# A three-layer decoder on eight cores: self-attention by float32 quadrants, re-ordered transfers and block order, a centring norm ahead of the last layer

## The chip, the cores and the metric

One Trainium2 chip, eight cores, one element of the batch on each core. Each core reads all weights for itself and nothing passes between cores. The metric is the device time in microseconds of the slowest core.

## The reference

Inputs per core: `x` and a context, both 128 rows of 512, float32. Each of three layers adds its result to its input and ends in a layer norm without gain or bias.

```
x = norm(x + self_attention(x))       # 32 query heads of 16, 8 key/value heads, rotary, causal, Wq/Wk/Wv/Wo
x = norm(x + cross_attention(x, ctx)) # 32 query heads of 128, 4 key/value heads;
                                      # 256 keys: 128 of the context and 128 of x
x = norm(x + ffn(x))                  # x @ base.T + base_b + 2 * sum over the 2 chosen of 8 experts of
                                      # weight_e * (x @ A_e.T) @ B_e.T, weights = softmax of the 2 largest gates
```

The matrices of self-attention are 512 wide, those of cross-attention are 512x4096 (queries), 512x512 (keys, values) and 4096x512 (output); the experts have rank 16.

## The kernel before

Every engine has a queue of its own, written out by hand, and waits on semaphores. Products are made in float32 accuracy in one of two ways. Where both operands are float32, TensorE makes the product in one instruction that appears as two records in the trace. Everywhere else each operand is split into a high part (`float32r`, a rounding copy) and a low part (the rest), and `passes` makes three `float32r` products: low by high, high by low, high by high.

**Weights.** `stream` holds 19 blocks of 512x512: keys (XK), values (XV), eight query blocks, eight output blocks, and BASE; LORA (expert matrices and gates) follows. Blocks come by SyncE's queue into a ring of four `raw` slots; block n waits until POOL has finished block n-4 (`w_split`). Each block is four pieces of 128x512. The high part of a piece (`wh`) is copied by ScalarE (`weights_high`, L636), for ten early pieces by VectorE (`weight_high`, L875); the low part (`wl`) of all 78 pieces is made by POOL (L307), in order of the blocks. `q_block(b)` and `o_block(b)` give the place of query block b and output block b in that order. `wh` and `wl` have six slots.

**Self-attention** goes by eight waves. Wave w takes four heads, one of each of four groups of key heads: `scores(w)` is one masking product (L391) and two `float32r` products of 512 columns (L394) against keys laid in blocks (`kt`: high and low in 32 rows for each head). `negated_maximum` (VectorE, L881), `exponentials` (ScalarE, L674, four instructions of 128 columns each with a sum read out), `normalize` (VectorE, L887 and L888), `transpose_probs` (TensorE, L314), `probs_copy` (ScalarE), `weigh_values` (TensorE, L422, four float32 products of 128 columns, the values of one head zero-padded to 128 columns), `attn_copy`, and `project_out` (L433). The projections are `project_kv` (L346) and `project_q` (L355), `rope_k` and `rope_q` follow on VectorE. `warm_up` (L338) puts bfloat16 products of the constant 1.0 where TensorE would be idle: ten at the start, six ahead of the transposes of the last layer. While `layer_norm` runs, TensorE makes `project_values(0)`; `project_keys(0)`, the keys of the context, is made between the first waves.

**Cross-attention** goes by 16 steps u of two heads (NU). In step u the queue of TensorE holds: `cross_scores(u + 1)`, `cross_transpose(u)`, half of a query block (`project_queries`, only for u < 12), `cross_out(u - 1)` (six products of 512 columns), `cross_values(u)` (six of 256). VectorE's part of a step is `split_out(u - 1)` (L967, L841), `cross_max(u + 1)` (L946), `cross_pt_low(u)`, `cross_norm(u + 1)` (L953, L955); ScalarE's is `cross_pt_high(u)`, `cross_exp(u + 1)` (L730), then four weight pieces. The sum of the outputs is kept in one bank (XY), to which x is added by a product with the identity (L596).

**Last layer.** After `layer_norm(1)` TensorE transposes x, ScalarE and VectorE split it, and TensorE makes the gates and low products (AGB, 136 columns), then the base matrix in halves of 256 columns (FFB), all in three passes. VectorE picks the two experts (L1031 to L1043) meanwhile, and `statistics(2)` and the last scaling end the kernel.

## Time and profile before

| | us |
|---|---|
| median of 3 runs | 149.14 (148.68 to 151.21) |
| profiled execution, its own time | 149.67 |
| span of its slowest core (first to last instruction) | 147.8 |
| spans of the eight cores | 146.4 to 147.8 |
| TensorE / weight loads / VectorE / ScalarE / POOL busy, share of the span | 94 / 75 / 64 / 70 / 70 % |

The profiled execution lies 0.53 us above the median and 1.87 us above its own span. Busy shares are averages over stages with different limits, so the stages have to be read one by one.

### The profile page before, as it was taken

How to read it: one execution, taken by the hardware profiler on the slowest of the kernel's cores; microseconds unless marked ns; L12 is line 12 of the kernel's file. 1: busy time of each engine (PE TensorE's matmuls, PEld its weight loads, DVE VectorE, ACT ScalarE, POOL GpSimd, SP SyncE). 2: the span in 40 equal slices, each digit the busy share in tenths (PEclk: the TensorE clock that was granted, in tenths of full speed). 3: DMA queues.
4: the chain of work that ended last, by engine and by line, in shares of the span. 5: the costliest groups of instructions: out<-in, count | busy, mean ns of one | idle time of the engine just before them, and what ended most of it. 6: DMA issues, size and time to landing. Idle time of an engine off the chain costs nothing.

```text
span 147.8 us, 2413 instructions; the slowest of 8 cores (146.4 to 147.8 us)
## 1 busy us (share of the span) xinstructions
PE 138.5 (94%) x779; PEld 111.6 (75%) x779; DVE 94.6 (64%) x226; ACT 104.0 (70%) x275; POOL 103.9 (70%) x92
## 2 busy tenths in 40 slices
PE   7869989999999999999999999999999999899960
PEld 2348567988666888989988998899988977654940
DVE  0333899996172336787768667686677688728552
ACT  3003999999739949999798788887987874412821
POOL 7403297655997995899999999999999998000000
PEclk9987999999999999999999999999999999999997
DMA  6898999936085284353673477357560000000001
GB/s 140 179 317 238 417 357 321 319 104 246 0 284 171 117 284 148 137 195 113 264 270 113 186 288 239 117 211 284 211 221 6 0 0 7 0 0 0 0 0 71
DMA packets 4766, 24.31 MB, mean 164 GB/s; under 512 B 657, under 2 KB 913, under 8 KB 2322
## 3 DMA queue, kind: packets, MB, share of 16 engines
q1 hardware_dynamic: 4610, 24.03, 47.3%
q8 instruction: 6, 0.10, 0.3%
q10 hardware_dynamic: 144, 0.13, 0.2%
q14 instruction: 6, 0.05, 0.1%
HBM read 23.89 MB, written 0.26 MB: 163 GB/s over the span
## 4 chain that ended last, share of the span: by engine, by line
PE 77%; DVE 10%; DMA 5%; ACT 3%; issue 2%; SPq 1%; ACTq 0%
PE bank L323 52%; PE bank L314 11%; PE bank L422 5%; DMA wq<-in_wq 5%; PE bank L355 2%; PE bank L433 2%; PE bank L394 2%; DVE stats L900 2%; ACT kt L636 1%; PE bank L391 1%; DVE wh L875 1%; DVE smax L881 1%; DVE x L915 1%; DVE xol L841 1%; PE bank L611 1%
## 5 line engine op out<-in xcount | busy, mean ns | idle before, releaser
L307 POOL TENSOR_TENSOR wl<-raw,wh 128x512 fp32r<-128x512 f32 x78 | 98.2, 1316 | 12.7 <-ACT wh L636 6.7
L636 ACT ACTIVATE wh<-raw 128x512 fp32r<-128x512 f32 x68 | 37.7, 632 | 0.0
L323 PE MATMUL bank<-wh,xtl 128*128 128x512 f32 (+2 forms) x52 | 20.7, 398 | 0.2 <-DVE xtl L841 0.2
L323 PE MATMUL bank<-wh,xth 128*128 128x512 f32 (+2 forms) x52 | 19.1, 367 | 0.0
L323 PE MATMUL bank<-wl,xth 128*128 128x512 f32 (+2 forms) x52 | 19.1, 367 | 0.0
L636 ACT ACTIVATE xpth<-bank 128x512 fp32r<-128x512 f32 x16 | 9.6, 600 | 12.9 <-PE bank L314 12.9
L730 ACT ACTIVATE bank<-bank,xmax 128x256 f32<-128x256 f32 x32 | 14.3, 447 | 0.3 <-DVE xmax L946 0.3
L955 DVE TENSOR_SCALAR xp<-bank,xsum 128x256 f32<-128x256 f32 x32 | 14.0, 480 | 0.6
L946 DVE TENSOR_REDUCE xmax<-bank 128x2 f32<-128x512 f32 x16 | 11.0, 686 | 3.8 <-PE bank L323 3.8
L967 DVE CAST xoh<-bank 128x256 fp32r<-128x256 f32 x16 | 6.8, 422 | 10.3 <-PE bank L323 10.3
L323 PE MATMUL bank<-wh,xol 128*128 128x512 f32 x32 | 13.0, 406 | 0.2
L841 DVE TENSOR_TENSOR xptl<-bank,xpth 128x512 fp32r<-128x512 f32 x16 | 11.0, 688 | 3.1 <-ACT xpth L636 3.0
L323 PE MATMUL bank<-wl,xoh 128*128 128x512 f32 x32 | 12.5, 391 | 0.0
L323 PE MATMUL bank<-wh,xoh 128*128 128x512 f32 x32 | 12.5, 391 | 0.0
L323 PEld LDWEIGHTS bank<-wh,xtl 128*128 128x128 f32 x52 | 9.9, 190 | 1.8 <-DVE xtl L841 0.7
L323 PEld LDWEIGHTS bank<-wh,xth 128*128 128x128 f32 x52 | 9.8, 188 | 1.8
L674 ACT ACTIVATE bank<-bank,smax 128x128 f32<-128x128 f32 x32 | 11.0, 347 | 0.0
L323 PEld LDWEIGHTS bank<-wl,xth 128*128 128x128 f32 x52 | 9.8, 189 | 1.1
L314 PE MATMUL bank<-ident,xp 128*128 128x128 f32 x64 | 9.7, 274 | 0.3 <-DVE xp L955 0.3
L323 PE MATMUL bank<-kh,xql 128*128 128x256 f32 x32 | 9.5, 297 | 0.0
L323 PE MATMUL bank<-xpth,vl 128*128 128x256 f32 x32 | 9.3, 289 | 0.1
L323 PE MATMUL bank<-kh,xqh 128*128 128x256 f32 x32 | 9.1, 283 | 0.0
(136 smaller groups left out, 306.3 us busy)
## 6 DMA issues: line engine op xcount, KB each, us to landing
raw<-in_stream SPq DMA_DIRECT2D x18, 1024.0 KB, 6.0
raw<-in_stream SPq DMA_DIRECT2D x2, 512.0 KB, 10.6
wo<-in_wo SPq DMA_DIRECT2D x1, 1024.0 KB, 14.8
raw<-in_lora SPq DMA_DIRECT2D x1, 528.0 KB, 4.3
wkv<-in_wkv SPq DMA_DIRECT2D x2, 256.0 KB, 4.8
wq<-in_wq SPq DMA_DIRECT2D x2, 256.0 KB, 7.2
wq<-in_wq SPq DMA_DIRECT2D x1, 512.0 KB, 8.1
xt<-in_xt SPq DMA_DIRECT2D x1, 256.0 KB, 3.0
```

Of the source, the lines that this page charges most:

```text
L307: pool.tensor_tensor(piece(wl, n, j), piece(raw, n, j), piece(wh, n, j).bitcast(F32), ALU.subtract).then_inc(w_split, 1)
L314: last = pe.transpose(dst[:, j * P:(j + 1) * P], s, ident[:])
L323: mm = pe.matmul(o, l, r, start=(first and i == 0), stop=(last and i == len(ops) - 1), skip_group_check=True)
L355: mm = pe.matmul(QB[a][:, 0:D // 2], xt[:, c, :], wq[:, a, c, :], start=(c == 0), stop=(c == C - 1))
L422: mm = pe.matmul(AT[j // 2][:, 0:T], vpad[:, GH * a + j, VPAD - h * HD:VPAD - h * HD + P], pt[:, w % 2, j, :], start=(h == 0), stop=(h == ...
L636: return act.activation(o, i, ACT.Copy, scale=scale)
L674: last = act.activation(s, s, ACT.Exp, bias=smax[:, g % 3, i:i + 1], accum_out=rsum[:, g % 3, 0, i:i + 1])
L730: last = act.activation(s, s, ACT.Exp, bias=xmax[:, u % 2, j:j + 1], accum_out=xsum[:, u % 2, 0, j:j + 1])
L841: return dve.tensor_tensor(o, whole, high.bitcast(F32), ALU.subtract)
L946: dve.tensor_reduce(xmax[:, u % 2, :], XS[u % 2][:, :].rearrange("p (j k) -> p j k", j=2), AX_X, ALU.max, negate=True).then_inc(xmax_set, 1)
L955: last = dve.tensor_scalar(xp[:, u % 2, j, :], XS[u % 2][:, j * KEYS:(j + 1) * KEYS], xsum[:, u % 2, 1, j:j + 1], None, ALU.mult)
L967: link(dve.tensor_copy(xoh[:, u % 2], XO[:, 0:2 * T]))
```

## The change

- **Self-attention in float32.** A wave is now one key head and its four query heads. Keys and queries are kept in float32, without a split. `scores` takes 32 rows (`QUAD`) of the operands for each wave, and four waves go to four groups of rows of the array and four banks (`SC` has four). The exponentials are written to SBUF without a sum; the sums come from products with a block of ones (`onepad`), made like the products with the values by `by_quadrant`: 32 columns of the array each, four groups of columns after one another. `attn_normalized` divides afterwards.
- **Transfers.** Query weights by halves and keys come first; the second half of the queries, the values and everything behind them in SyncE's queue wait until the earlier ones have landed. `x` is no longer loaded apart (`add_x` transposes the transposed x by a product with the identity).
- **Splits.** The high parts of the context and of XK and XV are made by POOL, none by VectorE; BASE and LORA are not split.
- **Keys by halves, and context products in the norm.** Keys are rotated, transposed and copied in two halves. `project_keys(0)` moves behind `project_out(3)`, beside the first norm.
- **Cross-attention.** `cross_values` and `cross_out` use the high part first and wait for the low part later. Steps 7 to 11 do half of a `cross_out` less, and steps 12 to 15 make them up (`OUT_HALVES`, in halves of a `cross_out`); query blocks come one place earlier in the order, output blocks one later.
- **Centring norm.** The second norm only subtracts the mean; the last layer works on the centred rows, the skip is added to the diagonal of BASE by POOL, the bias is multiplied by the deviation (three rows), the difference of the gates by its inverse, and the last norm's epsilon by the variance. All products of the last layer but the bias are single float32 ones.


The diff, cut to what is spoken of here:

```diff
 def q_block(b):
-    return 2 + b if b < 2 else 2 * b + 1
+    return 2 + b if b < 3 else 2 * b
...
 def o_block(b):
-    return 4 + 2 * b if b < QBLOCKS - 1 else 2 + 2 * QBLOCKS - 1
+    return 5 + 2 * b if b < QBLOCKS - 2 else 2 + QBLOCKS + b
...
+OUT_SLOTS = 4
+OUT_HALVES = [0] + [2] * 6 + [1] * 5 + [3] * 3 + [2]
...
+            def query_weights(a, half):
+                chunks = slice(half * C // 2, (half + 1) * C // 2)
+                sp.dma_start(wq[:, a, chunks, :], sa_wq[a, :, chunks, :]).then_inc(wq_in[2 * a + half], 16)
...
             sp.dma_start(xt[:], xt_in).then_inc(xt_landed, 16)
...
+            query_weights(0, 0)
             sp.dma_start(consts[:], table).then_inc(consts_in, 16)
...
-            sp.dma_start(wq[:, 1], sa_wq[1]).then_inc(wq_in[2], 16)
+            query_weights(0, 1)
+            sp.dma_start(wkv[:, :, 0:KD], sa_wkv[:, :, 0:KD]).then_inc(wk_in, 16)
...
+            sp.wait_ge(wq_in[0], 16)
+            query_weights(1, 0)
+            sp.wait_ge(wq_in[1], 16)
+            query_weights(1, 1)
+            sp.wait_ge(wk_in, 16)
+            sp.dma_start(wkv[:, :, KD:2 * KD], sa_wkv[:, :, KD:2 * KD]).then_inc(wv_in, 16)
             sp.dma_start(cx_raw[:], context).then_inc(cx_in, 16)
-            sp.dma_start(xin[:], x).then_inc(x_in, 16)
...
+                    sp.dma_start(wo[:], sa_wo).then_inc(wo_in, 16)
+                    sp.dma_start(raw[n][:, 0:C // 2, :], stream[n][:, 0:C // 2, :]).then_inc(first_values_in, 16)
+                    sp.dma_start(raw[n][:, C // 2:, :], stream[n][:, C // 2:, :]).then_inc(raw_in[n], 16)
...
+            pool.wait_ge(cx_in, 16)
+            pool.tensor_copy(cxh[:], cx_raw[:]).then_inc(cx_hi, 1)
...
+                if (n, j) in POOL_PIECES:
+                    if j < C // 2:
+                        pool.wait_ge(first_keys_in if n == XK else first_values_in, 16)
+                    else:
+                        pool.wait_ge(raw_in[n], 16)
+                    pool.tensor_copy(piece(wh, n, j), piece(raw, n, j)).then_inc(w_hi_pool, 1)
                 pool.wait_ge(*HIGH_SET(n, j))
                 pool.tensor_tensor(piece(wl, n, j), piece(raw, n, j), piece(wh, n, j).bitcast(F32),
                                    ALU.subtract).then_inc(w_split, 1)
...
+            def scores(half, slots):
+                pe.wait_ge(kt_copied, half + 1)
+                pe.wait_ge(qt_copied, half + 1)
+                for j in range(2):
+                    for r in slots:
+                        rows = slice(r * QUAD, (r + 1) * QUAD)
+                        mm = pe.matmul(SC[r][:, 2 * j * T:2 * (j + 1) * T], qt[rows, 2 * half + j, :], kt[rows, half, :],
+                                       start=False, stop=(j == 1), skip_group_check=True)
+                        if j == 1:
+                            mm.then_inc(s_ready, 1)
...
+            def by_quadrant(o, c, stationary):
+                for e in range(2):
+                    for quad in range(4):
+                        w, i = 2 * c + quad // 2, 2 * (quad % 2) + e
+                        mm = pe.matmul(o[quad * QUAD:(quad + 1) * QUAD, 0:T], stationary(w, (1 - e) * HD),
+                                       pt[:, w % 4, i, :], start=(e == 0), stop=(e == 1), skip_group_check=True)
+                return mm
+            def weigh_values(c):
...
             def cross_values(u):
                 g = u // 2 // BLOCK_G
-                pe.wait_ge(xpt_split, u + 1)
+                pe.wait_ge(xpt_hi, u + 1)
...
+                    ops += [(vl[:, s, g, :], xpth[:, u % 2, s, :]), (vh[:, s, g, :], xpth[:, u % 2, s, :])]
+                run(XO[:, 0:2 * T], ops, True, False)
+                pe.wait_ge(xpt_split, u + 1)
+                run(XO[:, 0:2 * T], [(vh[:, s, g, :], xptl[:, u % 2, s, :]) for s in range(2)], False, True)\
+                    .then_inc(xo_ready, 1)
...
+            def cross_out(u, heads=(0, 1)):
+                n, slot = o_block(u // 2), u % OUT_SLOTS
+                pe.wait_ge(xo_hi, u + 1)
                 if u % 2 == 0:
...
+                high, low = [], []
+                for j in heads:
...
+                    high += [(xoh[:, slot, cols], wl[n % SPLITS][:, h, :]), (xoh[:, slot, cols], wh[n % SPLITS][:, h, :])]
+                    low += [(xol[:, slot, cols], wh[n % SPLITS][:, h, :])]
+                run(XY[:], high, (u, heads[0]) == (0, 0), False)
+                pe.wait_ge(xo_split, u + 1)
+                mm = run(XY[:], low, False, (u, heads[-1]) == (NU - 1, 1))
...
             warm_up(WARM_START)
-            project_kv()
-            project_q(0)
             pe.wait_ge(made, 5)
-            transpose_k()
-            project_q(1)
+            masked(range(NS // 2 - 1))
+            project_q(0, (0, 1))
+            add_x((0, 1))
+            project_q(0, (2, 3))
+            add_x((2, 3))
+            project_k()
             transpose_q(0)
-            add_x()
-            scores(0)
-            scores(1)
+            project_q(1, (0,))
+            masked((NS // 2 - 1,))
+            transpose_k(0)
+            project_q(1, (1,))
+            scores(0, range(NS // 2))
+            transpose_k(1)
+            project_q(1, (2, 3))
+            project_v()
+            transpose_probs(0)
             transpose_q(1)
-            scores(2)
-            project_keys(0, (0, 1))
-            transpose_probs(0)
-            scores(3)
-            project_keys(0, (2, 3))
-            for w in range(1, NS):
-                transpose_probs(w)
-                if w + 3 < NS:
-                    scores(w + 3)
-                weigh_values(w - 1)
-                if w == NS - 2:
-                    project_out(0)
-            weigh_values(NS - 1)
+            transpose_probs(1)
+            masked((4, 5))
+            scores(1, (0, 1))
+            transpose_probs(2)
+            weigh_values(0)
+            transpose_probs(3)
+            masked((6, 7))
+            scores(1, (2, 3))
+            transpose_probs(4)
+            weigh_values(1)
+            transpose_probs(5)
+            project_out(0)
+            transpose_probs(6)
+            transpose_probs(7)
+            weigh_values(2)
+            weigh_values(3)
             project_out(1)
             project_out(2)
             project_out(3)
-            project_values(0, range(C - 1))
+            project_keys(0)
+            project_values(0, (0,))
+            transpose_x1()
+            project_values(0, (1, 2, 3))
+            project_keys(1)
             transpose_keys(0)
-            transpose_x1()
-            project_values(0, (C - 1,))
-            project_keys(1)
             project_queries(0)
             transpose_keys(1)
             project_values(1, (0,))
...
+                if u == NU - 1:
+                    cross_outs(2)
                 if u >= 1:
                     cross_transpose(u)
                 if b < QBLOCKS:
                     project_queries(b, (u % 2,))
-                if u >= 1:
-                    cross_out(u - 1)
+                cross_outs(OUT_HALVES[u])
                 cross_values(u)
...
-            cross_out(NU - 1)
...
+            cross_outs(2)
...
-                pe.wait_ge(x2_split, c // 2 + 1)
-                mm = run(AGB[:, 0:AG], passes(xth[:, c, :], xtl[:, c, :], gate_piece(wh, c), gate_piece(wl, c)),
-                         c == 0, c == C - 1)
+                if c % 2 == 0:
+                    pe.wait_ge(x2t_copied[c // 2], 1)
+                mm = pe.matmul(AGB[:, 0:AG], x2t[:, c, :], gate_rows(c), start=(c == 0), stop=(c == C - 1))
...
-                    run(FFB[a][:, 0:D // 2], passes(xth[:, c, :], xtl[:, c, :], piece(wh, BASE, c)[:, HALVES[a]],
-                                                    piece(wl, BASE, c)[:, HALVES[a]]),
-                        False, False)
-            pe.wait_ge(lw_split, 1)
+                    pe.matmul(FFB[a][:, 0:D // 2], x2t[:, c, :], base_rows(c)[:, HALVES[a]], start=(c == 0), stop=False,
+                              skip_group_check=True)
+            pe.wait_ge(std_set, 1)
+            pe.transpose(IDLE[0:BIAS_ROWS, 0:T], std_cols[:].bitcast(F32), ident[:]).then_inc(std_ready, 1)
+            pe.wait_ge(lw_copied, 1)
...
+                pe.matmul(FFB[a][:, 0:D // 2], lw[:], lora_rows()[:, HALVES[a]], start=False, stop=False,
+                          skip_group_check=True)
+            pe.wait_ge(std_copied, 1)
...
+            for a in range(2):
+                pe.matmul(FFB[a][:, 0:D // 2], std_rows[:], bias_rows[:, HALVES[a]], start=False, stop=True,
+                          skip_group_check=True).then_inc(ff_ready, 1)
...
                 act.wait_ge(max_set, g + 1)
-                if g >= 3:
-                    act.wait_ge(normed, g - 2)
+                if g >= 2:
+                    act.wait_ge(pt_ready, g - 1)
                 for i in range(GS):
-                    s = SC[g % 3][:, i * T:(i + 1) * T]
-                    last = act.activation(s, s, ACT.Exp, bias=smax[:, g % 3, i:i + 1], accum_out=rsum[:, g % 3, 0, i:i + 1])
+                    last = act.activation(probs[:, g % 2, i, :], SC[g % len(SC)][:, i * T:(i + 1) * T], ACT.Exp,
+                                          bias=smax[:, g % len(SC), i:i + 1])
...
+            probs_copy(0)
+            exponentials(2)
+            exponentials(3)
+            probs_copy(2)
+            exponentials(4)
+            exponentials(5)
+            probs_copy(4)
+            exponentials(6)
+            exponentials(7)
+            probs_copy(6)
+            probs_copy(7)
+            bring_table(ACT.Sqrt)
+            weights_high(4)
...
             deviation(0)
             weights_high(2)
+            keys_copy(0)
             rows_high(X1B, x1t_ready, x1_hi)
+            weights_high(2)
+            values_high(0)
             bring_table(ACT.Exp)
             weights_high(2)
-            values_high(0)
             keys_high(0)
             keys_copy(1)
-            weights_high(4)
+            weights_high(2)
             queries_copy(0)
             keys_high(1)
             queries_high(0)
+            weights_high(3)
             values_high(1)
-            weights_high(1)
+            weights_high(2)
             cross_exp(0)
...
+            def attn_normalized(c):
+                dve.wait_ge(sum_ready, c + 1)
+                if c < 2:
+                    dve.wait_ge(at_ready, c + 1)
+                link(dve.reciprocal(share_of[:, c % 2, :], SUM(c)))
                 dve.wait_ge(at_ready, c + 1)
-                dve.tensor_copy(attn_t[:, c, :], AT[c % 2][:, 0:T]).then_inc(at_copied, 1)
...
+            def centre(k, src, done):
+                moments(k, (src[:],))
+                for a in range(2):
+                    dve.tensor_scalar(x1[:, HALVES[a]], src[:, HALVES[a]], meanvar[:, k, 0:1], None, ALU.subtract)\
+                        .then_inc(done, 1)
...
-                dve.wait_ge(q_ready, a + 1)
-                rope_q(a)
+            rope_q(0)
+            dve.wait_ge(k_ready, 1)
+            rope_k(0)
+            rope_k(1)
...
-            attn_copy(2)
-            attn_copy(3)
+            rope_q(1)
+            values_in_blocks()
+            negated_maximum(2)
+            queries_scaled(1)
+            negated_maximum(3)
+            probs_copy(1)
+            negated_maximum(4)
+            negated_maximum(5)
+            attn_normalized(0)
+            probs_copy(3)
+            negated_maximum(6)
+            negated_maximum(7)
+            attn_normalized(1)
+            probs_copy(5)
+            attn_normalized(2)
+            attn_normalized(3)
             dve.wait_ge(proj_ready, 1)
...
             dve.wait_ge(xout_done, NU)
-            layer_norm(1, XY, x2_ready)
...
-            rows_low(X2B, x2_hi, x2_split)
+            centre(1, XY, x2_ready)
+            dve.wait_ge(x2t_ready, 2)
+            dve.tensor_copy(x2t[:, 2:4, :], X2B[1][:, 0:2 * T].rearrange("p (c n) -> p c n", c=2)).then_inc(x2t_copied[1], 1)
+            inverse_deviation(1, total=spread[:, 0:1])
             dve.wait_ge(ag_ready, 1)
```

## Rows read from the trace of the kernel before

**Rows 1.** Busy time by stage: us, PE, PEld, DVE, ACT, POOL (instructions), clock, DMA, GB/s
```profile
0.00:17.10 17.10, 14.57 (x44) 8.12 (x44) 6.31 (x19) 4.97 (x11) 5.79 (x14) 0.90 0.84 246
17.10:41.30 24.20, 23.70 (x145) 19.02 (x146) 18.12 (x40) 22.33 (x84) 17.75 (x14) 1.00 0.68 230
41.30:45.80 4.50, 4.10 (x21) 2.71 (x20) 3.66 (x11) 2.61 (x6) 4.50 (x5) 1.00 0.63 228
...
69.00:116.80 47.80, 47.80 (x298) 42.89 (x297) 34.31 (x75) 40.70 (x100) 47.80 (x39) 1.00 0.51 188
116.80:133.05 16.25, 15.53 (x86) 11.62 (x84) 11.40 (x25) 7.70 (x21) 8.41 (x7) 1.00 0.01 2
133.05:147.80 14.75, 9.57 (x61) 7.22 (x61) 8.31 (x33) 5.38 (x11) 0.00 (x0) 0.95 0.05 18
```

**Rows 2.** Chain that ended last, in order of time: start us, us, what
```profile
9.68 3.68 PE bank L355 x8
...
17.11 0.39 PE bank L391
...
25.64 0.89 PE bank L422 x8
...
38.72 2.59 PE bank L433 x6
...
45.79 5.86 PE bank L323 x24
...
102.10 0.44 PE bank L314 x4
...
111.78 0.44 PE bank L314 x4
```

**Rows 3.** The projections at the start, a window as in rows 1
```profile
9.60:13.40 3.80, 3.72 (x10) 2.90 (x11) 0.80 (x4) 0.63 (x1) 0.32 (x1) 0.55 0.88 231
```

**Rows 4.** ScalarE's timeline in one wave: start us, us, engine, line, operation
```profile
25.01 0.60 ACT L636 ACTIVATE pt<-bank 128x512 f32<-128x512 f32 x1
25.50 0.34 ACT L674 ACTIVATE bank<-bank,smax 128x128 f32<-128x128 f32 x1
25.75 0.20 ACT L674 ACTIVATION_READ_ACCUMULATOR bank<-bank,smax 128x1 f32 x1
25.84 0.34 ACT L674 ACTIVATE bank<-bank,smax 128x128 f32<-128x128 f32 x1
```

**Rows 5.** A group by line and shape: busy us, mean ns of one, idle before
```profile
L422 PEld LDWEIGHTS bank<-pt,vpad 128*128 128x128 f32 x64 | 8.1, 191 | 0.6 <-issue 0.3
```

**Rows 6.** POOL's timeline over the whole span
```profile
1.92 0.29 POOL L296 CAST identb<-ident 128x128 bf16<-128x128 f32 x1
...
13.08 1.27 POOL L304 TENSOR_TENSOR cxl<-cx_raw,cxh 128x512 fp32r<-128x512 f32 x1 [7.72 <-ACT cxh L636]
...
62.62 62.60 POOL L307 TENSOR_TENSOR wl<-raw,wh 128x512 fp32r<-128x512 f32 x50 [0.40 <-ACT wh L636]
```

**Rows 7.** VectorE's timeline: one rotation, two copies of high parts from SBUF to SBUF
```profile
13.40 0.42 DVE L850 TENSOR_TENSOR rot<-bank,consts 128x256 f32<-128x256 f32 x1 [2.93 <-PE bank L355]
...
22.11 1.33 DVE L875 CAST wh<-raw 128x512 fp32r<-128x512 f32 x1
...
24.77 0.42 DVE L875 CAST wh<-raw 128x512 fp32r<-128x512 f32 x1
```

**Rows 8.** DMA issues: count, KB of each, median us from issue to landing
```profile
raw<-in_stream SPq DMA_DIRECT2D x18, 1024.0 KB, 6.0
raw<-in_stream SPq DMA_DIRECT2D x2, 512.0 KB, 10.6
```

**Rows 9.** VectorE's timeline in the last stage: norms and final statistics
```profile
133.05 0.70 DVE L900 BATCH_NORM_STATS2 stats<-bank 128x6 f32<-128x512 f32 x1 [1.75 <-PE bank L323]
...
135.09 1.00 DVE L915 TENSOR_SCALAR x<-bank,meanvar,rms 128x256 f32<-128x256 f32 x2
...
142.54 0.78 DVE L900 BATCH_NORM_STATS2 stats<-bank 128x6 f32<-128x256 f32 x2 [0.71 <-PE bank L323]
```

517 lines of the change are left out of this document (258 added, 259 removed).

## The prediction, made before the changed kernel was run

> **What bounds the kernel now.** I read the cores first: their spans lie within 1.4 us, so any core stands for all. Then the stages [rows 1]: from 17.1 us to 116.8 TensorE is busy nearly all of the time, and from 69 to 116.8 POOL is as full as TensorE. At the start, in the norm (41.3 to 45.8) and in the last stage other things set the pace. Then the chain of waits [rows 2]: its pieces between 17.11 and 41.31 are nearly all TensorE's, so self-attention is bound by its products, though ScalarE is busy for 22.3 of the 24.2 us there and follows closely [rows 1]. Between 41.31 and 45.79 lies the norm, and from there TensorE's products run on in steps of 4.84 us (two steps: 102.10 to 111.78) [rows 2]. From 116.8 on the steps hold no query block; TensorE then has 15.53 us of work in 16.25 [rows 1]. The last stage has 9.6 us of TensorE in 14.75. So a gain must come from fewer products in self-attention, from holes in the last four steps, and from the last chain. Products within the steps are the same before and after.
>
> **Prices on TensorE.** A float32 product of 512 columns takes 0.86 us (two records; three products in 2.59) [rows 2], so one of 256 columns takes 0.43 and one of 128 takes 0.22, as `weigh_values` shows (four in 0.89) [rows 2]. A `float32r` product of 512 columns takes 0.24 (24 in 5.86), four transposes 0.44 [rows 2].
>
> **The open price: small tiles.** The new scores are 16 products of 256 columns on 32 rows; the new weighing is 64 products of 128 columns on 32 columns of the array, where there were 32. One after another that is 16 x 0.43 = 6.9 and 64 x 0.22 = 14.1 us. If the four groups run beside each other it is a quarter: 1.7 and 3.5. No row shows a small tile; these two are my ends. I take the lower one, because the four groups of rows read other partitions and write other banks, the four groups of columns write other partitions, and neither need each other's result; the other end is a rival. The queue changes between full and small tiles about 14 times. No row shows such a change either: at one end it costs nothing, at the other it shows one weight load (191 ns [rows 5]), 2.7 us in all; I take 0.9, nearer to nothing because today's changes from transposes to products show no hole.
>
> The Trainium skill speaks to this and partly against it: TensorE: Matmul & The Clock Gate, Packing small matmuls, has four row tiles at 3.07 times and three column tiles at 2.38 times, not four and three; TensorEngine Tiling (Array Packing), Key Properties, says that a change of tiling mode drains the engine. By these figures, an estimate from those pages, scores and weighing would be 2.2 and 5.9 us, and the whole kernel 138 us; this trace has no tile of either kind.
>
> **Part 1, the start.** Before, the first product of scores begins at 17.11 [rows 2]: the first queries start at 9.68, behind keys and values, and they run at a clock of 0.55 [rows 3], the lower level of 1.2 GHz. Now the query halves come right behind the transposed x and later transfers are held back, so I put the end of the first query projection at 8.5 (7.3 at the full clock, 9.9 at the lower one for all of it). Then the rotation of queries (four VectorE instructions, the longest 0.42 [rows 7]; 1.3), that of half of the keys (0.8), its transposes and copy (0.8): the scores begin at 11.4. Ends: 10.2 and 13. That is **5.7 us** earlier. Holding transfers has a price: everything behind the waits in SyncE's queue starts later by up to some 3 us, the context, XK, `wo` and XV; against that x (256 KB) is not loaded. I take these as even.
>
> **Part 2, the waves.** ScalarE's work for a wave was four exponentials at 0.34 and a copy at 0.5 [rows 4]. The next instruction after an exponential (25.50) begins at 25.75, so that without the read of the sum an exponential costs 0.25; I take that (ends 0.25 and 0.34). Eight waves: 32 x 0.25 = 8.0, and five of the copies at 0.5, 2.5; three copies move to VectorE. VectorE keeps the eight maxima, gets three copies and the divisions, and loses `normalize` and the copies of weights; it was busy for 18.1 of 24.2 us [rows 1] and stays below ScalarE. TensorE has 0.9 + 0.9 of scores, 3.5 of weighing, 3.5 of transposes, 3.5 of output, 2.8 of masks and rest projections: 15, less than before. So ScalarE sets the pace: scores and first maximum 1.6; ScalarE 10.5 plus 0.75 of holes, found by laying out the three queues one behind the other (one wait for the first transposes, one for the maximum of wave 6); then the last weighing 1.3 and three output products 2.6. Sum 16.75, with the changes of shape **17.65 against 24.2**, a gain of 6.55. Ends: 16.75 and 20.5 (exponentials at 0.34).
>
> **Part 3, the norm.** Before, 4.48 us pass from the last output product (41.31) to `project_keys(1)` (45.79) [rows 2], with 12 products inside. Now 12 products of `project_keys(0)` (2.8) and 3 (0.7) lie ahead of the transposes of x (0.9), 9 behind (2.1): 6.5. The norm itself (2.6) is hidden, so this gives back 2.0 of the 12.25: the products that stood among the waves are here now. `project_keys(1)` begins at 11.4 + 17.65 + 6.5 = 35.55, **10.2 us** earlier than 45.79.
>
> **Part 4, the steps.** Steps 0 to 11 cost the same. Steps 7 to 11 give 5 half outputs (0.7 each) to the steps 12 to 15. In these the work is 30 products of 512 columns (6.9), 42 of 256 (at 0.12, 5.0), 16 transposes (1.8) and the identity (0.9): 14.6 of 16.25. The postponed halves and the use of the high part first cover the holes: **1.6 us** (ends 0.8 and 1.7). The two more `xo` slots mean that no split waits for an output: output u-4 is always done.
>
> **Part 5, the last layer.** From the statistics at 133.05 to the first half of x took 2.6 us (135.09 + 0.56) [rows 9]; without the chain of small instructions it is 1.5. Copies take the place of high and low (0.45 less), the gates take 0.9 for 1.4. Against that the inverse deviation (1.05) now stands in VectorE's queue ahead of the choice of experts, and float32 base products take 3.4 for 2.8. Statistics began 6.9 us after the first half of x (142.54) [rows 9]; now 6.7. Sum **1.3 us** (0.5 to 2).
>
> **Part 6, what must keep up: POOL.** It makes one low part in 1.25 us (50 in 62.6) without a hole [rows 6], nearly TensorE's pace (4 pieces in a step of 4.84). It loses six pieces at the end, but in self-attention it makes 9 high parts and 9 low parts in its order, and every later piece stands behind them. A copy of 512 columns on POOL isn't in the trace; one of 128 took 0.29 [rows 6]. Ends 0.45 and 1.27 (the two-input one); I take 0.65, as most of the short one is fixed. A pair is then 2.0. Context until 14, XK first half landing at about 16 (10.6 us after its issue [rows 8]), four pairs until 24, XV until 32. Fifty pieces later, at 94.6, the first half of the last query block is ready; TensorE wants it at 107.4 - 10.2 - 2.1 (three halves postponed) = 95.1. So POOL is just in time, with 0.5 us to spare, only because that block comes one place earlier (5 us). The ring of four slots follows the same clock: block n lands 6.0 us after its issue [rows 8]. Each microsecond of lateness beyond that costs one. The small products for bias and diagonal at the end of POOL's queue have 10 us.
>
> One thing helps POOL: a high part copied by VectorE took 1.33 us beside a POOL piece and 0.42 without the overlap [rows 7]; such copies are gone. SBUF — State Buffer, Practical consequences, in the Trainium skill, says that copies in a two-port mode and POOL lock each other out; the trace agrees, and the sum would be the same without the rule.
>
> **Sum.** 149.67 (own time of the profiled execution; 1.87 over its span) - 10.2 - 1.6 - 1.3 = **136.6 us**. The median before is 149.14, 0.5 lower, which I leave alone.
>
> **Rivals.**
> 1. *Tiles run beside each other only in part.* Groups of rows one after another, columns not: TensorE's sum in the waves rises by 5.1 to 20.1 and takes the lead, 140. For it: no row shows two products at once; against it: different partitions and banks. The other way round, columns one after another: sum 25.5, projection ends at 37.8, total 145.
> 2. *POOL leads.* Copy at 1.1 and XV late by 1 us: its start into the blocks moves from 32 to about 36.5, 4 us beyond the slack: 140. For it: 47.80 of 47.80 us busy [rows 1]; against it: ScalarE's and POOL's holes at the start are larger than the extra work.
> 3. *Slower.* No tile overlaps another, and each record also shows part of its weight load. Without overlap alone, the total is 150.4, no change. A weight load takes 191 ns [rows 5]; if each of the 128 weighing records took that in place of 0.11, 10 us more: 161. It decides from 0.012 us per record on (160 records, 152.1 is 2% over the median). Against it: such loads are hidden today, where four products take 0.89.
> 4. *Nothing moves*: serial tiles with hidden loads, 150.4.
>
> **How the numbers follow.** A measurement of this kernel can tell 2% from no change. Forecast 136.6, with its own ends 132 to 139: 0.60. Tiles partly in parallel, 138 to 142: 0.12. POOL leads, 139 to 143: 0.10. Columns one after another, 145: 0.06. No change, 150: 0.04. Slower, 161: 0.08. Faster is the first four, 0.88. The range from 132 to 143 takes in the open costs and leaves out 0.18.
>
> **What would show it.** In the profile after: scores and weighing as records that start within some ten ns of each other (part 2); first scores near 11.4; ScalarE's exponentials 0.25 apart; last output product near 29; `project_keys(1)` near 35.5; POOL without a hole from about 16 us to about 112, with a copy of about 0.65; no wait of TensorE for POOL's `wl`; steps 12 to 15 without holes; centred rows 1.5 us after the last output. The prediction is wrong if tiles don't overlap, if the clock stays at its lower level through the waves, or if TensorE waits for `wl` in the steps.

## The result, and the profile after

The changed kernel takes **138.75 us** (median of 6 runs, 138.16 to 141.06) against 149.68 for the kernel before on the same chip (148.68 to 151.21, 6 runs): ratio 0.927, 95% interval 0.920 to 0.934. The profiled execution took 139.37, its span on core 2, the slowest, is 137.6; the other spans lie between 134.4 and 136.2. Medians and ranges count every execution; ratios leave out those that ran in the chip's slower state, in which the cores of a die show a lower clock and the time is longer.

The stages of core 2, cut where TensorE begins the first scores, ends the last output product, begins `project_keys(1)`, and where the statistics of the last layer begin (columns as in [rows 1]):

```profile
0.00:13.50 13.50, 10.76 (x42) 6.65 (x42) 2.70 (x14) 2.25 (x4) 2.44 (x17) 0.87 0.69 160
13.50:32.50 19.00, 18.70 (x221) 12.94 (x222) 13.49 (x25) 15.46 (x44) 16.52 (x18) 1.00 0.99 310
32.50:38.30 5.80, 5.80 (x29) 4.72 (x28) 3.65 (x11) 3.63 (x8) 5.80 (x6) 1.00 0.74 253
38.30:123.60 85.30, 85.30 (x516) 74.95 (x515) 58.56 (x124) 66.85 (x161) 81.26 (x70) 1.00 0.49 167
123.60:137.60 14.00, 8.36 (x42) 5.75 (x40) 7.97 (x35) 5.35 (x11) 0.00 (x0) 0.97 0.05 19
```

Read beside [rows 1, 2]: the start is 3.6 us shorter (13.5 for 17.1), the waves 5.2 (19.0 for 24.2), the norm 1.3 longer (5.8 for 4.5), the steps 1.95 shorter (85.3 for 87.26), the last stage 0.75 (14.0 for 14.75). Together 10.2, the whole difference of the spans. From 13.5 to 123.6 TensorE is busy but for 0.3 us: after the change the kernel is bound by products and transposes nearly throughout.

The chain of waits in the waves, in order of time (start us, us, what), shows the small tiles and the one wait that isn't TensorE's:

```profile
13.52 1.15 PE bank L474 x16
...
22.40 1.06 PE bank L474 x8
23.46 0.58 PE bank L385 x4
24.05 1.06 PE bank L496 x32
...
25.19 0.97 DVE share_of L1030
...
26.39 0.69 DVE pt L1016
...
27.85 1.89 PE bank L496 x64
29.73 2.77 PE bank L523 x6
32.50 3.45 PE bank L394 x15
35.95 0.44 PE bank L385 x4
36.39 3.71 PE bank L394 x16
```

L474 are the scores, each product two records: eight products on four groups of rows take 1.15, but the later halves, four products on only two groups, take 1.06. L496 is the weighing on four groups of columns: 16 products in 1.06 (1.01 the first time), 32 in 1.89. L1030 is the division's reciprocal, 0.97 us for 128 columns.

The start of core 2, TensorE's timeline, and the windows in which its clock fell:

```profile
6.24 1.25 PE L418 MATMUL bank<-wq,xt 128*128 128x256 f32 x4 [1.90 <-DMA wq<-in_wq]
...
8.13 1.91 PE L418 MATMUL bank<-wq,xt 128*128 128x256 f32 x4
```

```profile
6.20:7.30 1.10, 1.06 (x5) 0.93 (x6) 0.00 (x0) 0.00 (x0) 0.00 (x0) 0.90 0.84 266
7.30:8.30 1.00, 1.00 (x6) 1.00 (x5) 0.00 (x0) 0.00 (x0) 0.00 (x0) 0.50 0.78 236
8.30:10.10 1.80, 1.80 (x7) 1.43 (x6) 0.00 (x0) 0.00 (x0) 0.00 (x0) 0.50 0.63 122
```

TensorE idled 1.90 us for the first half of `wq`, and about a microsecond after it began again the granted clock fell from the upper level to the lower, 1.2 GHz, and stayed there to 10.5. The two groups of projection records shown, with the transposes of x between them, took 3.80 us; on core 6 the same work took 2.33, so the lower clock cost core 2 1.5 us. The other seven cores had shorter pauses, a granted clock of 1.00 from 6.2 to 10.2, and began the scores earlier. The next latest, core 0, lost most of its time to a transfer, the second half of `wq`:

```profile
7.72 1.13 PE L418 MATMUL bank<-wq,xt 128*128 128x256 f32 x4 [1.63 <-DMA wq<-in_wq]
```

By core, first scores begin at

| core | 0 | 1 | 2 | 3 | 4 | 5 | 6 | 7 | median |
|---|---|---|---|---|---|---|---|---|---|
| first scores, us | 12.32 | 11.06 | 13.52 | 11.63 | 11.72 | 11.11 | 10.47 | 12.11 | 11.68 |

(before: 15.76 to 17.14, median 16.09). Every later stage has one length on all eight cores of this profile, within 0.05 us: waves 18.98, norm 5.81, steps 85.3, and 8.49 from the statistics after the last output to the final ones; from there to the end it takes 5.3 to 5.5. So the time of this execution is **the start of the slowest core plus a constant**. In the profile before it was so too: core 7, the slowest, is the only one whose granted clock fell in the start (to 0.50, from 9.8 to 13.2), and it began the scores 0.8 us behind the next.

### The profile page after: what moved, and what is told of

The parts are those of the page before. It is cut to its first block, busy times and chain, and to the rows that moved or that the text cites. A ratio compares the mean times of both kernels' runs of the same rounds, so it can differ in the third digit from the quotient of the medians.

```text
span 137.6 us, 2502 instructions; the slowest of 8 cores (134.4 to 137.6 us)
## 1 busy us (share of the span) xinstructions
PE 128.9 (94%) x846; PEld 105.0 (76%) x846; DVE 86.4 (63%) x209; ACT 93.5 (68%) x228; POOL 106.0 (77%) x109
## 4 chain that ended last, share of the span: by engine, by line
PE 88%; DVE 4%; DMA 4%; issue 1%; ACT 1%; SPq 0%; DVEq 0%
PE bank L394 57%; PE bank L385 12%; DMA wq<-in_wq 4%; PE bank L418 3%; PE bank L496 3%; PE bank L750 3%; PE bank L474 2%; PE bank L523 2%; PE bank L442 1%; DVE stats L1039 1%; PE bank L463 1%; PE bank L743 1%; DVE share_of L1030 1%; PE bank L426 1%; PE bank L435 1%
## 5 line engine op out<-in xcount | busy, mean ns | idle before, releaser
L359 POOL TENSOR_TENSOR wl<-raw,wh 128x512 fp32r<-128x512 f32 x72 | 90.2, 1307 | 0.6
L769 ACT ACTIVATE wh<-raw 128x512 fp32r<-128x512 f32 x64 | 35.5, 632 | 0.5 <-PE bank L394 0.5
L769 ACT ACTIVATE xpth<-bank 128x512 fp32r<-128x512 f32 x16 | 9.6, 600 | 13.2 <-PE bank L385 13.2
L394 PE MATMUL bank<-wh,xtl 128*128 128x512 f32 x40 | 17.0, 426 | 0.0
L394 PE MATMUL bank<-wh,xth 128*128 128x512 f32 x40 | 15.8, 394 | 0.0
L394 PE MATMUL bank<-wl,xth 128*128 128x512 f32 x40 | 15.7, 394 | 0.0
L394 PE MATMUL bank<-wh,xol 128*128 128x512 f32 x32 | 10.5, 390 | 0.0
L394 PE MATMUL bank<-kl,xqh 128*128 128x256 f32 x32 | 9.0, 283 | 0.0
L803 ACT ACTIVATE probs<-bank,smax 128x128 f32<-128x128 f32 x32 | 8.9, 377 | 0.1
L394 PEld LDWEIGHTS bank<-wh,xth 128*128 128x128 f32 x40 | 7.5, 188 | 1.8
L394 PEld LDWEIGHTS bank<-wl,xth 128*128 128x128 f32 x40 | 7.6, 189 | 1.1
## 6 DMA issues: line engine op xcount, KB each, us to landing
raw<-in_stream SPq DMA_DIRECT2D x4, 512.0 KB, 11.3
```

Of the source, the lines that this page charges most:

```text
L359: pool.tensor_tensor(piece(wl, n, j), piece(raw, n, j), piece(wh, n, j).bitcast(F32), ALU.subtract).then_inc(w_split, 1)
L394: mm = pe.matmul(o, l, r, start=(first and i == 0), stop=(last and i == len(ops) - 1), skip_group_check=True)
L769: return act.activation(o, i, ACT.Copy, scale=scale)
L803: last = act.activation(probs[:, g % 2, i, :], SC[g % len(SC)][:, i * T:(i + 1) * T], ACT.Exp, bias=smax[:, g % len(SC), i:i + 1])
```

## The experiments

All are edits of the changed kernel unless said otherwise; each ratio is to the kernel before, with its 95% interval. Stage lengths are read as above, on all eight cores. Where a ratio's interval overlaps that of the changed kernel (0.920 to 0.934), the total shows no difference, and the argument rests on the stage lengths. For the start one profile is not enough: in the nine profiles of kernels that start as the changed kernel does (the profile after, experiments 4 to 9, 11 and 12), the median core begins the scores at 11.25 to 12.32 us and the latest at 11.61 to 13.79.

**1. More warm-up products, 14 for 6.**

```
-WARM_START, WARM_NORM = 6, 6
+WARM_START, WARM_NORM = 14, 6
```

> Changed kernel with 14 warm-up products at the start in place of 6, which fill the hole between 4.3 and 6.2 us. Theory (the hole costs the clock): the projections between 6.2 and 10.1 us, at a granted clock of 0.50 to 0.90 now, run at 1.00, their 3.9 us become about 2.3, the scores begin near 12.0 in place of 13.5, and the kernel is about 1.5 us faster (138.75 to some 137.3). Rival (the clock falls whatever stands ahead, or the start waits for transfers): scores still near 13.5, no change.

Measured: 139.06, ratio 0.931 (0.927 to 0.936). TensorE's timeline on core 2:

```profile
0.78 5.35 PE L409 MATMUL bank<-const-bfloat16-1.0 128*1 128x512 bf16 x14 [0.78 <-PEq L1259]
...
6.72 1.03 PE L418 MATMUL bank<-wq,xt 128*128 128x256 f32 x4
```

On all eight cores the first four projection records take 1.03. In the nine profiles with six warm-ups they take 1.03 to 2.05, and on six cores 2.04 or 2.05 although the granted clock of the profile reads 1.00 there; the fall to 0.50 ahead of the scores is in only two of these 72 cores. So the durations show what the warm-ups do, and the granted clock alone doesn't. From first projection to first scores all cores now need 5.8 to 5.9 us (5.8 to 7.8 in the profile after); part of that is that no core waits for the second half of `wq` any more, since the first projection begins later. The warm-ups and masks last until about 6.7, behind the landing of `wq` on most cores, and the median of first scores is 12.52, later than in any of the nine profiles. The latest, 13.10, is within their range. The scores at 12.0 and the 137.3 us that I expected didn't come.

**2. Ten warm-up products.** The same edit with 10.

> Changed kernel with 10 warm-up products at the start. With 14 they lasted until 6.7 us on every core: the projections then ran at the full clock and the scores began 5.8 us after the first projection (5.8 to 7.8 us after it in the changed kernel), but that projection itself was later. Theory: with 10 the warm-ups and masks end near 5.7, the projections follow at the full clock, the scores begin between 11.5 and 12.1 on all cores (10.5 to 13.5 in the changed kernel), and as the slowest core counts, the kernel is 1 to 1.4 us faster. Rival: a wait for the landing of the first queries on slow cores lets the clock fall again: slowest scores still at 13 or later.

Measured: 138.34 (138.15 to 138.63), ratio 0.928 (0.922 to 0.933). First scores at 10.79 to 12.19, median 11.77; the latest is 1.3 us earlier than in the profile after, but one of the nine profiles with six warm-ups has 11.61. The first four projection records take 1.03 to 1.10 on all cores. The interval overlaps that of the changed kernel, so the 1 to 1.4 us that I expected are not shown.

**3. The three waits that hold transfers taken out.** They stand in SyncE's queue ahead of later loads.

```
-            sp.wait_ge(wq_in[0], 16)
...
-            sp.wait_ge(wq_in[1], 16)
-            sp.wait_ge(wk_in, 16)
```

> Changed kernel without the three waits that hold back the later transfers; same order of transfers. Theory (holding brings the first weights earlier): the first query half lands at 6.1 now; without the holds it and the keys share with later transfers and land 1 to 2 us later, the scores begin 1 us or more later, while the context lands earlier than 14.4. Rival (the holds are idle): the first landings stay, the context and the first key block land 2 us earlier, POOL starts earlier, no change of the total or 0.5 us faster.

Measured: 139.27, ratio 0.930 (0.925 to 0.936). The first projection begins at 5.44 (median of cores) in place of 4.95, first scores at 12.26 in place of 11.68. In turn the context reaches POOL at 11.78, not 14.37 (POOL's timeline, of x_free and then of after):

```profile
11.78 0.61 POOL L345 CAST cxh<-cx_raw 128x512 fp32r<-128x512 f32 x1 [8.50 <-DMA cx_raw<-in_context]
```

```profile
14.37 0.61 POOL L348 CAST cxh<-cx_raw 128x512 fp32r<-128x512 f32 x1 [11.09 <-DMA cx_raw<-in_context]
```

Holding the transfers back delays the context on seven of the eight cores (11.9 to 14.6 us with the waits, 11.3 to 12.4 without). That it brings the start forward isn't shown: a median of 12.26 lies inside what kernels with the same waits have. In the total neither shows.

**4. Weighing products with values on one group of columns.** The products with the values all write partitions 0 to 31, and the other partitions hold an identity product; so this kernel doesn't compute self-attention.

```
-                        mm = pe.matmul(o[quad * QUAD:(quad + 1) * QUAD, 0:T], stationary(w, (1 - e) * HD),
+                        mm = pe.matmul(o[quad * step:quad * step + QUAD, 0:T], stationary(w, (1 - e) * HD),
...
-                by_quadrant(AT(c), c, lambda w, o: vpad[:, w, o:o + QUAD]).then_inc(at_ready, 1)
+                pe.matmul(AT(c), identb[:], identb[:], start=True, stop=True, skip_group_check=True)
+                by_quadrant(AT(c), c, lambda w, o: vpad[:, w, o:o + QUAD], 0).then_inc(at_ready, 1)
```

> Changed kernel in which the 32 products with the values all write the same 32 columns of the array and the same 32 partitions (the other partitions of the context hold a product of two identities instead of results; the sums stay as they are). Theory (the four groups of columns run beside each other, 8 products in about 0.46 us): the eight products with the values take 8 x 0.22 = 1.75 us in place of 0.6, the eight with the ones stay at 0.5; four times 1.2 is 4.8 us more of TensorE in the waves, some of it in holes, so 3 to 5 us slower. Rival (a small tile is cheap by itself, groups or not): both kinds stay equal, no change.

Measured: 144.59 (144.17 to 145.87), ratio 0.967 (0.962 to 0.972). The chain of waits on core 2 has the eight products of the sums, still on four groups of columns, then the identity product, then the eight products with the values:

```profile
20.65 0.57 PE bank L496 x16
21.23 0.16 PE bank L517
21.39 1.86 PE bank L496 x16
```

Eight products one behind the other take 1.86, 0.23 each, where eight beside each other take 0.57, and 0.47 within a row of 32 (1.89 in the profile after). The waves last 25.3, 6.3 more, of which four identity products are 0.6. I had expected 3 to 5 us in all.

**5. The same, and all scores on rows 0 to 31.** Scores too are then not the reference's.

```
-                        rows = slice(r * QUAD, (r + 1) * QUAD)
+                        rows = slice(0, QUAD)
```

> As the last one, and all scores take the same 32 rows (the scores of one key head stand for four). Theory: eight products of 256 columns take 3.4 us in place of 1.15, four take 1.7 in place of 1.06; 3.6 us more than the last kernel on TensorE, most of it on the path: 6 to 8 us slower than the changed kernel, about 145 to 147. Rival (rows don't overlap either, 1.15 us is the price of small row tiles): no change against the last one.

Measured: 151.33 (149.88 to 152.54), ratio 1.012 (1.007 to 1.018), where I had expected 145 to 147. With the scores and the products with the values serial, all that the change brings is gone, though the sums still run on four groups of columns. TensorE on core 2, and the windows behind:

```profile
13.43 3.74 PE L474 MATMUL bank<-kt,qt 32*128 32x256 f32 x16
...
17.58 1.91 PE L418 MATMUL bank<-wq,xt 128*128 128x256 f32 x4
```

```profile
17.10:18.00 0.90, 0.90 (x4) 0.82 (x4) 0.08 (x1) 0.17 (x1) 0.90 (x2) 0.50 1.18 350
...
20.00:21.00 1.00, 1.00 (x9) 1.00 (x9) 0.85 (x4) 0.27 (x2) 0.92 (x2) 0.79 1.09 279
```

Eight products take 3.74 for 1.15. Right behind them the granted clock falls to the lower level for some 3 us, though TensorE never paused: four records that take 1.03 in the changed kernel take 1.91 here. That is so on four of the eight cores (1, 2, 5 and 7); their waves last 30.8 to 30.9 us, and 29.5 on the four whose clock stayed at 1.00 behind the same products. So 1.3 us of this kernel's waves is that clock, and 4.2 more than in experiment 4 are the serial scores.

**6. Copies ahead of divisions.** `probs_copy(3)` and `probs_copy(5)` stand ahead of `attn_normalized(0)` and `(1)` on VectorE.

```
+            probs_copy(3)
             attn_normalized(0)
-            probs_copy(3)
...
+            probs_copy(5)
             attn_normalized(1)
-            probs_copy(5)
```

> Changed kernel in which VectorE copies the transposed weights of waves 3 and 5 ahead of the division of the chunk, not behind it. Theory: the reciprocal (0.97 us) and the product behind it stand ahead of the copy of wave 5, which TensorE waits for at 27.2; with the copy first that hole and the idle stretch before it close, the waves (scores to last output product, 18.98 on every core) take 18.0 to 18.4, the rest is unchanged. Rival: TensorE's own queue has the work anyway, 18.9.

Measured: 138.53 (138.05 to 139.46), ratio 0.930 (0.923 to 0.938). The waves last 19.08, not 18.98: TensorE no longer waits for the copy, but now 0.23 us for the divided output of the waves before, as the reciprocal now ends later. My expectation was wrong.

**7. No reciprocal.** The sums are copied instead, so the division is missing.

```
-                link(dve.reciprocal(share_of[:, c % 2, :], SUM(c)))
+                link(dve.tensor_copy(share_of[:, c % 2, :], SUM(c)))
```

> Changed kernel with a plain copy of the sums in place of their reciprocal, so that the context is multiplied by the sums and not divided. It prices the reciprocal of 128x128, 0.96 us each. Theory: a copy takes 0.29, so 0.67 us less on the one place where the division lies on the chain: waves 18.3 in place of 18.98. Rival: nothing, as it is hidden.

Measured: 138.91 (138.16 to 139.09), ratio 0.930 (0.922 to 0.937). The instruction falls from 0.96 to 0.29 us, but the waves only from 18.98 to 18.73 (shortest of the cores). The chain of waits on core 2 says why:

```profile
11.31 1.15 PE bank L474 x16
...
13.69 0.89 PE bank L435 x8
...
16.51 1.06 PE bank L474 x8
17.57 0.59 PE bank L385 x4
18.16 1.01 PE bank L496 x32
...
25.39 1.89 PE bank L496 x64
27.27 2.77 PE bank L523 x6
```

All of it, the lines left out too, is TensorE: the bound of the waves is 18.73 us of products and transposes, and the reciprocal adds 0.25 to it, not the 0.67 that I had expected.

**8. No delayed half outputs.**

```
-OUT_HALVES = [0] + [2] * 6 + [1] * 5 + [3] * 3 + [2]
+OUT_HALVES = [0] + [2] * 15
...
-                if u == NU - 1:
-                    cross_outs(2)
```

> Changed kernel with a whole output in each of steps 1 to 15 and one at the end, none postponed; order of the blocks, slots and high part first as changed. Theory (the postponed halves close the holes of the steps 12 to 15): the steps, 85.30 us from keys of x to the last output on every core, take 1.0 to 1.6 us more. Rival (the high part first closes them alone): 85.3 to 85.7.

Measured: 140.17 (139.47 to 140.46), ratio 0.938 (0.931 to 0.944). The steps last 86.61 to 86.65 on all cores, 1.3 more. And the profile has a thing beside the question: four cores took 6.1 to 6.8 in the norm, not 5.8. ScalarE's timeline on core 7:

```profile
29.78 2.19 ACT L767 ACTIVATE wh<-raw 128x512 fp32r<-128x512 f32 x4 [2.39 <-DMA raw<-in_stream]
31.88 0.28 ACT L874 ACTIVATE rms<-meanvar,eps 128x1 f32<-128x1 f32 x1
```

Four high parts stand ahead of the norm's square root in ScalarE's queue and wait for a block of weights. They begin at 29.5 to 31.3 us on the cores whose norm took 6.3 us or more, here and in experiments 6 and 7; the waves end there at 29.9 to 31.9, and the square root is late for them. This is a next limit for an earlier start.

**9. The changed kernel again.**

> The changed kernel again, unaltered, to stand beside the next run on the same chip: 138.5 to 139.0 us. If the time is the start of the slowest core plus a constant, the latest first product of scores of the eight cores in its profile, plus 124.1 (18.98 + 5.80 + 85.3 + 14.0) and plus 1.8 outside the span, gives the profiled time within 0.2 us. A rival, that cores differ in later stages too, would leave a larger rest.

Measured: 139.25 (138.27 to 140.37), ratio 0.930 (0.924 to 0.936). Latest first scores at 12.85 on core 0: 12.85 + 124.1 = 136.95, span 137.0, profiled time 138.78. The rule holds to 0.1 for the core that sets the time. Core 3, which began at 11.16, took 6.70 in the norm, as cores in experiment 8 did, and ended only 0.6 us before core 0. No core's granted clock fell in the start here: core 0 was the latest because it waited 1.53 us for the second half of `wq`, and its first four projection records took 1.59.

**10. Ten warm-ups, and the square root behind two high parts, not four.**

```
+WARM_START, WARM_NORM = 10, 6
...
+            weights_high(2)
+            deviation(0)
             weights_high(4)
-            deviation(0)
-            weights_high(2)
```

> Ten warm-up products in place of six, and ScalarE's square root of the first norm behind two high parts of weights in place of four. Four warm-ups more keep TensorE busy until the first query weights land, so that no core falls to the lower clock (latest first scores at 12.2 in place of 13.5) while half of the cores start some 0.3 later. On cores whose stream lands late, the norm from the last output product to project_keys(1) took up to 6.8 us because four casts stood ahead of the square root; now 5.8 on every core. Both together: 138.1 to 138.5 us, 0.2 to 0.7 below the unaltered kernel on the same chip. Rival: the casts that are now behind the square root come late and keys wait for them, the norm stage 6.3 or more on all cores and no gain.

Measured: 139.72 (137.93 to 140.22), ratio 0.925 (0.918 to 0.932), beside 0.930 (0.924 to 0.936) of the unaltered kernel on the same chip. The first four projection records take 1.03 to 1.10 on all cores, as in experiments 1 and 2. The norm is 5.80 to 5.81 on all eight cores; so it was in the profile after, so one profile doesn't show that the moved root did it. That this version beats the changed kernel isn't shown either.

**11. Five microseconds more on POOL.**

```
+            for i in range(4):
+                pool.tensor_tensor(cxl[:], cx_raw[:], cxh[:].bitcast(F32), ALU.subtract).then_inc(late, 1)
+                pool.wait_ge(late, i + 1)
```

> GpSimd gets four more two-input pieces of 1.25 to 1.27 us in front of the low part of the context, 5.0 us of work that nobody reads. Theory (just in time): in the changed kernel the half of the last query block that TensorE wants first at about 98.4 is ready at 95.2, so that 3.2 of the 5.0 us are covered and TensorE waits some 1.8 us in the steps, which last 86.5 to 87.8 in place of 85.3; the kernel 140.0 to 141.5 us. Rival one: GpSimd has more air than that and nothing moves, 138.3 to 139.2. Rival two: the delay is shown at once, because the keys of the context wait for their low part: waves and norm 2 to 5 us longer, 141 to 144, and the steps unchanged at 85.3.

Measured: 141.41 (141.31 to 142.40), ratio 0.949 (0.943 to 0.955). POOL's timeline, the sum of TensorE's waits (us, times, longest) and the chain of waits, all of core 1:

```profile
15.37 5.31 POOL L351 TENSOR_TENSOR cxl<-cx_raw,cxh 128x512 fp32r<-128x512 f32 x4
```

```profile
PE bank L397 <- POOL wl L362: 1.2, 2, 0.9
```

```profile
36.07 51.36 POOL wl L362 x41
...
87.45 6.71 DMA raw<-in_stream
...
94.18 0.03 ACT wh L772
```

The chain runs through POOL's pieces from 20.8 to 87.4 with pauses of at most 0.07 us, then through a transfer that had to wait for its slot in the ring, then through that block's high part on ScalarE. From first scores to the last statistics the cores need 112.1 to 114.0 in place of 110.1: 2.0 to 3.9 of the added 5.3 us show, so 1.4 to 3.3 us of lateness on POOL are covered. The steps took about 2 of it (3.2 on core 5), the norm the rest. The amount was as expected; that part of it falls in the norm wasn't.

**12. The inverse deviation ahead of the centring.**

```
                 moments(k, (src[:],))
+                inverse_deviation(k, total=spread[:, 0:1])
                 for a in range(2):
                     dve.tensor_scalar(x1[:, HALVES[a]], src[:, HALVES[a]], meanvar[:, k, 0:1], None, ALU.subtract)\
...
-            inverse_deviation(1, total=spread[:, 0:1])
```

> In the last stage the inverse deviation (some 1.0 us of small VectorE instructions and a square root) again stands ahead of the two centred halves of x. Theory: the gain of the last stage comes from taking this chain off the path, so that its cost returns: from the statistics after the last output to the final statistics 9.3 to 9.6 us in place of 8.49, the kernel 139.4 to 140.2. Rival: the chain only moved, because the choice of experts waits for the inverse deviation anyway; the stage stays at 8.5 to 8.8 and the time within 0.3 us of the changed kernel.

Measured: 139.78 (139.56 to 142.26), ratio 0.935 (0.928 to 0.942). From statistics to final statistics all cores took 9.56, 1.07 more, as expected. VectorE's timeline on core 2, of this kernel and then of after:

```profile
123.18 0.70 DVE L1039 BATCH_NORM_STATS2 stats<-bank 128x6 f32<-128x512 f32 x1 [1.36 <-PE bank L394]
...
125.20 0.88 DVE L1072 TENSOR_SCALAR x<-bank,meanvar 128x256 f32<-128x256 f32 x2
```

```profile
123.61 0.70 DVE L1039 BATCH_NORM_STATS2 stats<-bank 128x6 f32<-128x512 f32 x1 [1.36 <-PE bank L394]
...
124.56 0.87 DVE L1071 TENSOR_SCALAR x<-bank,meanvar 128x256 f32<-128x256 f32 x2
...
127.12 0.21 DVE L1055 TENSOR_SCALAR rms<-squares,rms 128x1 f32<-128x1 f32 x1
...
127.37 0.17 DVE L1190 MAX8 top<-bank 128x8 f32<-128x8 f32 x1
```

x begins 2.02 us behind the statistics here, 0.95 in the changed kernel. There the chain of small instructions ends at 127.33, just ahead of MAX8 at 127.37, in time that VectorE spent waiting for the gates.

## Why the prediction was right, and where it was wrong

The forecast of 136.6 was 2.8 below the profiled 139.37, within its range; the direction was right, and so was the mechanism that carries it, the small tiles beside each other. The engine that paces the waves and the core that paces the start were wrong, and those two terms have the largest errors. Against the forecast: start 2.1 us late, waves 1.3 too long, last stage 0.55 too long; norm 0.7 shorter, steps 0.35 shorter.

**Part 1, the start: 13.52, not 11.4, beyond its end of 13.** What failed is "so any core stands for all". The spans before lay within 1.4 us, but in the start the slowest core was a special one: its scores began at 17.11 behind a fall of the clock (median of the cores 16.09), and I set a typical time after beside it. The median core then met the term (11.68), but the metric is the slowest of eight. Of the 2.1 us, 1.5 lie ahead of the end of the first query projection (10.04 for 8.5) and 0.6 behind it: rotation, transposes and copies take 3.5 where I had 2.9, on core 6 with its full clock too. What made core 2 slow was the late half of `wq` and the records at half pace behind the pause. With 10 or 14 warm-ups no core of three profiles has such records (experiments 1, 2 and 10); late landings alone still spread the cores, as experiment 9 shows, where the start of the slowest core again gives the total.

**Part 2, the waves: 18.98, not 17.65; "so ScalarE sets the pace" failed.** TensorE sets it, as before the change. My sum for TensorE was 15, the measured one is 18.73 (experiment 7), and the difference stands in its terms (measured ones summed from the chain of experiment 7). Scores 1.8 against 3.27 (1.15 and twice 1.06): the parallelism I took for all 16 products is there only where four waves go together, and two groups of rows give only half of it. Transposes of weights 3.5 against about 4.5: four cost 0.59 between small tiles, not the 0.44 of a quiet stretch. Weighing 3.5 against 3.91. Masks, rest projections and transposes of keys and queries 2.8 against about 3.4. Output products 3.5 against 3.63. The price of shape changes, 0.9, I had put on top of ScalarE's chain and not into TensorE's sum; it can't be told apart in the rows, and may be what the transposes pay. ScalarE's exponential was as forecast, 0.27 for 0.25. The reciprocal was in no sum: 0.96 us four times, of which 0.25 shows in the waves.

**The open price, small tiles: right.** One behind the other, the products with values alone cost 5.7 us in the waves, and together with the scores the time goes to 151.33. That price carries the whole change: 12.6 us lie between that kernel and the changed one, 0.6 of them identity products, and the change gains 10.9. Rival 4 had 150.4 for all tiles serial, but in experiment 5 the sums still run beside each other. Serial they would cost 1.3 us more for each of the four groups of waves (1.86 for 0.57), which, with the identity products taken off, makes about 156 by estimate: rival 4 was priced some 5 us too low. The measured ratios are 3.25 on four groups of rows (3.74 to 1.15) and 3.3 to 4.0 on four of columns (1.86 to 0.57, or to 0.47 within a row of 32). The Trainium skill, TensorE: Matmul & The Clock Gate, in Packing small matmuls, has 3.07 for four row tiles and 2.38 for three column tiles; this trace agrees on rows within 6%, and has more on columns with one tile more. The second rule that I weighed, from the Trainium skill, TensorEngine Tiling (Array Packing), Key Properties, is that a change of tiling mode drains the engine. No row shows a hole for it, as TensorE was busy for 18.70 of 19.00; but four transposes between small tiles took 0.59 for 0.44, so a cost of that size at the changes isn't excluded.

**Part 3, the norm: 5.80, not 6.5.** The 15 products ahead of the transposes took 3.45 (3.5 in the sum), the four transposes of x 0.44 (0.9), the nine products behind 1.91 (2.1). The norm is hidden, as said; on some cores, experiment 8 shows it uncovered by ScalarE's queue, which I had not named.

**Part 4, the steps: -1.95, a little beyond its end of 1.7.** Experiment 8 gives 1.3 to the delayed outputs. The sum had 30 products of 512 columns at 0.23, where its own price was 0.24; by that the work is 15.0 and the gain 1.3. The remaining 0.6 I didn't take apart; the use of the high part ahead of the low one and the two more `xo` slots are left for it.

**Part 5, the last stage: -0.75, not -1.3.** The mechanism is shown by experiment 12: the chain put back costs 1.07, and up to the final statistics the change had gained 1.0 (8.49 against 9.49). The first half of x was done 1.44 us behind the statistics, as forecast (1.5); the term that was mis-sized is the stretch behind it, 7.05 us in place of 6.7 (6.9 before). From the final statistics to the end the two slowest cores differ by 0.2 (5.5 after, 5.3 before), but the cores of either profile spread as much there (5.3 to 5.5 after, 5.3 to 5.4 before).

**Part 6, POOL: right in price, too tight in slack.** The copy took 0.61 (forecast 0.65), XV's pieces are done at 32.6 (32), the later ones follow at 1.25 each without a hole to 112.6, and no wait for `wl` shows. I gave 0.5 us of slack; experiment 11 measures 1.4 to 3.3. Rival 2 (POOL leads, 140) needed POOL 4.5 us later than forecast, at 36.5; it was 0.6 later.

**The rivals.** Rival 1 (tiles partly parallel, 140) did happen in one respect: scores on two groups run half as parallel, 1.5 us. Rival 3's weight loads of 191 ns didn't show: a serial product of the weighing took 0.23 us where the full-width one took 0.22, and a serial product of the scores 0.47 for 0.43. That is 0.005 and 0.02 us per record, in the mean over its 160 records (128 and 32) 0.008, less than the 0.012 that it needed.

## What to carry to other kernels

Price a metric that is the slowest of eight cores from the slowest core on both sides: here the stages behind the first had nearly one length everywhere, and 3 us of spread in the first decided the total. Before naming the engine that leads after a change, write each engine's sum with the shapes and groupings that the code will really issue, since a tile that runs alone or in twos gives back most of its gain. Work on an engine's queue is hidden only as long as what stands ahead of it has landed; look at what each short instruction on a critical chain stands behind.

## What the runs showed of the hardware

- A VectorE reciprocal of 128x128 float32 took 0.96 us, a copy of the same 0.29. The Trainium skill, VectorE: DVE Perf Modes, First, the fixed hardware budget, describes the reciprocal as an iterative divide with a repeat count of 8; the rows show 3.3 times a copy.
- Behind 3.7 us of products on 32 rows, one after the other and without a pause, the granted clock fell to 0.50 for some 3 us on four of eight cores and stayed at 1.00 on the other four (experiment 5). Behind the same products on four groups of rows (1.15 us) it stayed at 1.00 on all.
- Four products on two groups of rows took 1.06, eight on four groups 1.15; eight on one group 3.74.
- In the start the three cores that idled 1.90, 1.95 and 2.04 us ahead of the first projection (one each in the profile after, experiment 3 and experiment 4) fell to a granted clock of 0.50 at about 7 us. The pause alone doesn't decide it: core 1 of experiment 8 idled 2.24 us behind its first projection and kept 1.00.
- Four float32 records of 256 columns took 1.03 at full pace, and 2.04 or 2.05 on six cores whose granted clock reads 1.00 in the profile; so the pace of TensorE is read from the records, beside the clock.
